# An attention loop's order on TensorE and VectorE, and the byte alignment of matmul operands

### What does this kernel compute?

```python
x = x + attention(x)   # 32 query heads, 8 key/value heads, d 128, 512 cached keys in pages + 128 new ones
x = x + lora_linear(x) # x W^T + 0.5 (x A[label]) B^T
x = x + mixture(x)     # x W^T + 2 * sum over top 2 of 8 experts of gated rank-16 terms
x = x + swiglu_lora(x) # 512 -> 1376 -> 512, a rank-16 LoRA per batch on gate, up and down

def attention(x):
    q, k, v = project(x)                    # q: 32 heads, k and v: 8 heads
    q, k = rope(rmsnorm(q)), rope(rmsnorm(k))
    s = q @ concat(k_cache[pages], k).T / sqrt(128)
    p = softmax(where(valid, s, -1e30))
    return (p @ concat(v_cache[pages], v)).reshape(...) @ Wo.T
```

### Which lines change?

Four edits:

1. DVE calls `w_high` before `mask_min(n, 2)` instead of after `normalise(n, 2)` and `make_mask`, the extra one of step 0 too.
2. DVE calls `kt_low(n+1)` before `pt_low(n, 1)` instead of after it.
3. PE deals the 12 matmuls of `project_out` as 2, 8 and 2: two before `transpose_p(n, 1)`, eight between it and `transpose_p(n, 2)`, and two after that. Before it was 9 between the two and 3 after the second. The order of the 12 among themselves is the same.
4. `spare` is 64 bytes per partition wider, `seq_i` and `seq_f` (64 bytes together) stand at the end of the attention's tensors, and `own_rows` is 128 bytes per partition instead of 24, of which the same 24 are used.

```diff
-        spare = sb("spare", [P, 16])
+        spare = sb("spare", [P, 32])
...
-        seq_i = sb("seq_i", [P, B], I32, where=att)
-        seq_f = sb("seq_f", [P, B], where=att)
         w_raw = sb("w_raw", [P, 2, PW], where=att)
...
         rsum = sb("rsum", [P, REP], where=att)
+        seq_i = sb("seq_i", [P, B], I32, where=att)
+        seq_f = sb("seq_f", [P, B], where=att)
...
-        own_rows = sb("own_rows", [P, QB + HB])
+        own_rows = sb("own_rows", [P, 32])
...
-            sp.dma_start(own_rows[:], t["own"]).then_inc(s_small, 16)
+            sp.dma_start(own_rows[:, 0:QB + HB], t["own"]).then_inc(s_small, 16)
...
                 normalise(n, 1)
+                if first:
+                    w_high(PIECES - 1, 1)
+                if w:
+                    w_high(n + PIECES, par)
                 mask_min(n, par, 2)
...
                 if n + 1 < B:
                     make_mask(n + 1)
-                if first:
-                    w_high(PIECES - 1, 1)
-                if w:
-                    w_high(n + PIECES, par)
                 if not first:
                     o_low(n - 1)
                 pt_low(n, 0)
                 mask_min(n, par, 3)
                 if nxt:
                     qt_low(n + 1)
+                    kt_low(n + 1)
                 pt_low(n, 1)
-                if nxt:
-                    kt_low(n + 1)
                 normalise(n, 3)
...
-            def project_out(n, heads):
-                if heads[0] == 0:
+            def project_out(n, begin, end):
+
+                if begin == 0:
                     pe.wait_ge(o_lo, n + 1)
                     pe.wait_ge(w_lo, (n // B) * PIECES + PIECES)
                 at = group_at(n) + WWO
-                for h in heads:
-                    last = product(pe, misc_ps, lambda k: o_pair[:, k, h, :],
-                                   lambda k: w_pair[:, k, ds(at + h * HID, HID)], h == 0, h == REP - 1)
-                if heads[-1] == REP - 1:
+                for i in range(begin, end):
+                    h, (j, k) = i // 3, ((0, 0), (0, 1), (1, 0))[i % 3]
+                    last = pe.matmul(misc_ps, o_pair[:, j, h, :], w_pair[:, k, ds(at + h * HID, HID)],
+                                     start=i == 0, stop=i == 3 * REP - 1)
+                if end == 3 * REP:
                     last.then_inc(wo_done, 1)
...
+                if not first:
+                    project_out(n - 1, 0, 2)
                 transpose_p(n, 1)
                 if not first:
-                    project_out(n - 1, (0, 1, 2))
+                    project_out(n - 1, 2, 10)
                 transpose_p(n, 2)
                 if not first:
-                    project_out(n - 1, (3,))
+                    project_out(n - 1, 10, 12)
```

More of the change, by code:

```diff
@@ L1204, in _ @@
             values(NT - 1, 1, False)
-            project_out(NT - 1, range(REP))
+            project_out(NT - 1, 0, 3 * REP)
             def transpose4(bank, src):
```

### What did one profiled run look like?

One profiled execution on the slowest core, in us unless ns is written; L12 is line 12 of the kernel. 1 busy time (PEld: TensorE's weight loads), 2 busy tenths in 40 slices (PEclk: granted clock), 3 DMA queues, 4 the chain that ended last, 5 costly groups with the idle time before them and its releaser, 6 DMA issues.

```text
span 1507.2 us, 26831 instructions
## 1 busy us (share of the span) xinstructions
PE 1437.8 (95%) x8204; PEld 1244.5 (83%) x8204; DVE 1168.6 (78%) x2236; ACT 854.9 (57%) x2044; POOL 755.0 (50%) x730
## 2 busy tenths in 40 slices
PE   2899999999999999999999999999998899899999
PEld 2788888888888888888888888888886677788887
DVE  4788888888888888888888888888887555554544
ACT  1566666666666666666666666666664222443332
POOL 5555556555555656555655555565442002354442
PEclk9899999999999999999999999999999799999999
DMA  4422222222222222222222222221315500343341
GB/s 124 138 64 64 62 75 61 61 65 65 64 72 66 60 64 65 64 66 74 60 61 65 65 64 75 62 52 47 119 40 154 98 25 1 99 124 116 104 123 68
DMA packets 110031, 112.89 MB, mean 75 GB/s; under 512 B 38560, under 2 KB 79264, under 8 KB 109632
## 3 DMA queue, kind: packets, MB, share of 16 engines
q1 hardware_dynamic: 109888, 111.17, 26.2%
HBM read 108.26 MB, written 7.86 MB: 77 GB/s over the span
## 4 chain that ended last, share of the span: by engine, by line
PE 72%; DVE 19%; issue 7%; DMA 1%; ACT 1%; POOL 1%; SPq 0%; POOLq 0%; DVEq 0%
PE banks L293 21%; PE banks L295 20%; PE banks L294 20%; PE banks L1145 8%; DVE pt_pair L777 3%; DVE k_sin L765 3%; DVE q_cos L758 3%; DVE kv_raw L771 2%; DVE w_pair L823 2%; DVE o_pair L777 1%; DVE k_cos L765 1%; DMA w_raw<-in_w_att 1%; PE banks L1332 1%; PE banks L1318 1%; PE banks L1210 1%
## 5 line engine op out<-in xcount | busy, mean ns | idle before, releaser
L616 ACT ACTIVATE prob<-prob,nbias 128x640 f32<-128x640 f32 x256 | 210.2, 822 | 168.5 <-DVE nbias L801 168.4
L801 DVE CUSTOM_DVE_ANT_0 prob<-banks,mask,q_rs 128x640 f32<-128x640 f32 x256 | 219.7, 875 | 66.2 <-PE banks L295 66.1
L777 DVE TENSOR_TENSOR pt_pair<-banks,pt_pair 128x640 fp32r<-128x640 f32 x256 | 209.5, 818 | 61.3 <-ACT pt_pair L612 61.2
L612 ACT ACTIVATE pt_pair<-banks 128x640 fp32r<-128x640 f32 x256 | 179.4, 701 | 62.1 <-PE banks L1145 62.1
L1145 PE MATMUL banks<-ident,prob 128*128 128x128 f32 x1280 | 184.2, 275 | 19.2 <-DVE pt_pair L777 19.2
L811 DVE TENSOR_SCALAR prob<-prob,rsum 128x640 f32<-128x640 f32 x256 | 192.9, 753 | 9.1
L293 PE MATMUL banks<-w_pair,x_pair 128*128 128x256 f32 (+1 forms) x512 | 179.0, 350 | 21.1 <-POOL w_pair L451 21.1
L1145 PEld LDWEIGHTS banks<-ident,prob 128*128 128x128 f32 x1280 | 150.7, 141 | 49.8 <-issue 31.8
L294 PE MATMUL banks<-w_pair,x_pair 128*128 128x256 f32 (+1 forms) x512 | 173.7, 339 | 0.0
L295 PE MATMUL banks<-w_pair,x_pair 128*128 128x256 f32 (+1 forms) x512 | 173.6, 339 | 0.0
L293 PE MATMUL banks<-kt_pair,qt_pair 128*128 128x320 f32 x512 | 164.9, 322 | 2.3 <-DVE kt_pair L777 2.2
(11 more groups left out here) (190 smaller groups left out, 3740.8 us busy)
## 6 DMA issues: line engine op xcount, KB each, us to landing
kv_raw<-in_kv SPq DMA_DIRECT2D x1024, 32.0 KB, 1.7
w_raw<-in_w_att SPq DMA_DIRECT2D x64, 320.0 KB, 3.1
w_raw<-in_fw SPq DMA_DIRECT2D x66, 256.0 KB, 3.5
x_raw<-in_xT SPq DMA_DIRECT2D x64, 256.0 KB, 3.2
fb_all<-in_gu_b SPq DMA_DIRECT2D x32, 176.0 KB
fb_raw<-fb_all SPq DMA_DIRECT2D x22, 256.0 KB, 4.1
acc<-in_x SPq DMA_DIRECT2D x1, 2048.0 KB, 10.5
w_raw<-in_w SPq DMA_DIRECT2D x2, 1024.0 KB, 5.6
```

The lines of the kernel that those rows point to most:

```text
L612: act.activation(pt_pair[:, 0, h].rearrange("p c n -> p (c n)"), pt_ps, ACT.Copy).then_inc(pt_hi, 1)
L616: act.activation(prob[:, h, :], prob[:, h, :], ACT.Exp, bias=nbias[:, h:h + 1], scale=-1.0, accum_out=psum_row[:, h:h + 1]).then_inc(exped, 1)
L777: dve.tensor_tensor(pair[1], src, pair[0].bitcast(F32), ALU.subtract).then_inc(lo_sem, 1)
L801: dve.tensor_tensor_reduce(out=prob[:, h, :].rearrange("p (a n) -> p a n", a=2), in0=score_ps[h % 2][:, :, 0:HALF], in1=mask[:, n % B, :]. ...
```

### How fast was the old version?

| what | value |
|---|---|
| runs | 1509.75 us median of 3 (1506.15 to 1510.91) |
| profiled execution | 1509.0 us; its span 1507.2 us; mean granted clock 0.989 |
| PE busy | 1437.8 us (95% of the span), 8204 matmuls |
| DVE busy | 1168.6 us (78%) |
| ACT busy | 854.9 us (57%) |
| POOL busy | 755.0 us (50%) |
| DMA | 112.89 MB, 26.2% of 16 engines on the main queue |
| chain that ended last | PE 72%, DVE 19%, issue 7% |

### What did the forecast say?

TensorE was taken to bound the kernel, idling in the attention loop at a hole set by DVE's chain. Steady steps 17.6 plus mask steps 3.1, alignment 0, gave 20.7: 1509.0 - 20.7 = 1488.3 us, range 1473 to 1497.

### Faster or slower?

New time over old: 0.9853, so faster.

| what | before | after |
|---|---|---|
| runs, side by side on one chip | 1507.95 us median of 4 (1504.76 to 1510.91) | 1485.72 us median of 4 (1484.76 to 1486.96) |
| ratio, 95% interval | | 0.9853 (0.9829 to 0.9878) |
| profiled execution, its span | 1509.0, 1507.2 us | 1484.76, 1483.0 us |
| mean granted clock | 0.989 | 0.992 |

Faster by 22.2 us by the medians, where 20.7 had been forecast. The page of the kernel after: the busy line, and the first line of the chain that ended last.

What follows compares the result with a forecast made beforehand.

Steps and rivals of the forecast that it cites:

- w_high: Attention loop: moved into DVE's 0.96 wait before mask_min(n,2), it leaves DVE's chain, pt_low(n,0) ending at 718.74 instead of 719.06.
- ACT is what is late next: Attention loop: DVE gains 0.32 up to pt_low(n,0), after which o_low and pt_low(n,0) wait for ACT's o_high and pt_high(n,0).
- Mask steps: Steps that also build a mask on DVE: hole of 0.78 cut to 0.34, seven steps, together 3.1 us.
- Output projection and `kt_low`: Two matmuls ahead close the hole before transpose_p(n,1); with kt_low ahead of pt_low(n,1), 0.03 stays before transpose_p(n,2).
- kt_low takes the place of the 0.26 for which DVE waited: DVE before pt_low(n,1): kt_low fills its 0.26 wait and the 0.32 gained, so pt_low(n,1) starts at 720.80.
- Rival 2: Hole moves on to transpose_p(n,3), normalise(n,3) held by x_low, or to transpose_p(n,2): 0.16 per step, 9 back, 1497; chance 0.1.
- Rival 3: Slower: POOL's q_sin holds w_high in its new place; hole of 0.85 instead of 0.39, +26, 1535; chance 0.04.
- Rival 4: The hole before transpose_p(n,1) was set by ACT, not DVE, so the edit gains little: 1506 to 1509; chance 0.02.
- Rival 1: Alignment counts: w_pair's matmuls in the loop speed up once aligned, 1488 - 14 = 1474; chance 0.17.
- alignment term: Operand addresses in the loop and later stages: taken as 0, between bounds of -14 and +2 us.
- upper bound of 14: w_pair's 512-column matmuls down from 0.2326 to 0.226: 10 us over 64 steps, plus 3.5 for gate and up.
- the same rate shows at both kinds of address: Reason for alignment at 0: the down projection, all operands off, goes at 0.228 with 512 columns, like aligned values matmuls.

Runs made afterwards that it cites:

- e3_whigh_only: Kernel before with only w_high moved up ahead of mask_min(n, 2); deal 9/3, kt_low and addresses as before: 1489.1 us, ratio 0.9871.
- e5_no_ktlow: Kernel before with w_high moved up and the deal 2/8/2, kt_low left behind pt_low(n, 1), addresses of before: 1505.21 us, ratio 0.9983.
- e15_whigh_ktlow: Kernel before with w_high and kt_low moved up, the deal left at 9/3, addresses of before: 1502.65 us, ratio 0.9957.
- e7_whigh_held: Kernel after with w_high one place later, behind mask_min(n, 2), where POOL's q_sin is running: 1504.44 us, ratio 0.9976 against the kernel before.
- e1_align_only: Kernel before with the memory changes alone (spare, seq_i and seq_f, own_rows): 1502.23 us against 1506.89, ratio 0.9968.
- e6_all_off64: Kernel after with everything behind ident moved 64 bytes off a multiple of 128: 1487.54 us, ratio 0.9862 against the kernel before.
- e12_off16: Kernel after with everything behind ident moved 16 bytes off a multiple of 128: 1487.05 us, ratio 0.9854 against the kernel before.
- e2_order_only: Kernel after with the addresses of before, so only the three order changes: 1488.85 us, ratio 0.9877 against the kernel before.
- e4_out_only: Kernel before with only the output projection dealt 2/8/2; DVE's order and addresses of before: 1505.62 us, ratio 0.9987.

### Why was the prediction right?

**w_high.** Forecast 0.36 per steady step (0.39 - 0.03), measured 0.34, and `e3_whigh_only` shows it is this edit's (0.32 by itself). The reading of the earlier trace rows held: the hole was the width of DVE's chain, and `w_high` the one part of it that nobody waited for. "ACT is what is late next" held too: ACT's o_high ends at 702.91 + 0.60 = 703.51 in the step shown, and DVE's o_low starts 0.04 behind it, at 703.55. transpose_p(n, 2) comes 2.45 behind transpose_p(n, 1)'s start, on the forecast to the hundredth.

**Mask steps.** Forecast 0.44 per step, with PE 0.31 later at transpose_p(n, 2) than in a steady step; measured 0.43 and 0.31. The sum counted seven of them, 3.1 us; the six behind step 0 gave 2.3, and step 0's 1.0 can't be told from its scatter. Late steps: forecast nothing, measured 0.02 each.

**Output projection and `kt_low`.** Forecast as harmless together, and they are (17.16 against 17.17). But the step "kt_low takes the place of the 0.26 for which DVE waited" gave only half of the reason. Its worth is that normalise(n, 3) gets away before POOL's `x_low`. The prediction had this at 721.8 against 722.2, 0.4 ahead; the trace after has 708.07 against 708.44, 0.37 ahead. That each of the two edits by itself would lose the quarter microsecond was not worked out; the sum put both at nothing and did not say that one is the other's cover. That the sum came out is in this part luck: either one left out would have cost nearly the whole gain (`e5_no_ktlow`, `e15_whigh_ktlow`).

**Rival 2** (the hole moves on) did not come true in the change, and its mechanism is real: `e5_no_ktlow` has it, at 0.25 per step where the rival priced 0.16, since project_kv is late behind it as well as transpose_p(n, 3). The change lies 0.37 us of start time away from it.

**Rival 3** (slower, `w_high` held by `q_sin`): after has `w_high` done 0.39 before `q_sin` starts. In `e7_whigh_held` it does meet `q_sin`, and is held 0.14 only. The rival's price, 0.46 per step, supposed `w_high` to start just behind `q_sin`'s start; one place later it meets only its end. That case has not been run, so its price is neither shown nor excluded; 1535 was not near. **Rival 4** (the hole was set by ACT) is excluded by `e3_whigh_only`, which moves nothing of ACT's and closes the hole.

**Rival 1 and the alignment term.** This is the term that was mis-sized: 0 in the sum. Beside the old order the runs show 4.7 (`e1_align_only`, interval 3.0 to 6.6), of which its trace has 2.2 in the loop, 0.9 in the feed-forward block and 0.2 to 0.5 between them. Beside the new order the traces show less, 0.3 in the loop and the same in the rest. The upper bound of 14 took `w_pair`'s distance from start to start down to that of the values matmuls, 0.226; it came down from 0.2327 to 0.2292 with `x_pair`, half of it, and the 256-column matmuls of project_kv got slower by as much time. By the prediction's own tests, "the feed-forward stage gets shorter by a microsecond or more" was just not met (0.9); "spacing still 0.233" was wrong, and so was "the down projection's too unchanged". The failed step is "the same rate shows at both kinds of address". It rests on one reading of four distances, 0.228. Over its whole trace the down projection went at 0.2299 before and at 0.2286 after, so it was not at the full rate; and the rows were sorted by one operand's address, where for `w_pair` and `x_pair` the pair counts.

By the rule of the Trainium skill that the prediction weighed ("SBUF — State Buffer", section "Specifications (TRN2)", lines of 16 bytes), a shift by a multiple of 16 bytes costs nothing, as the prediction read it. For a shift of everything together the runs agree (`e6_all_off64` and `e12_off16`, within 1.8 us of after); for a shift of `w_pair` by 64 against `x_pair` the rate differs (0.2327 against 0.2292), and there the measurement decides. The 24 bytes of `own_rows` are no multiple of 16, so this reading did not cover the feed-forward block's part of the change.

**The total.** 20.7 forecast for the order. Measured with the order alone, 18.0 (`e2_order_only`, by ratio 16.0 to 21.1), and with the addresses 22.2 (18.4 to 25.8). The median of after lies 2.6 below the forecast of 1488.3. By the traces the loop gave 20.1 instead of 20.7, with step 0's doubtful 1.0 in it, and the feed-forward block 0.9 that the sum did not have. The rest lies mostly in the clock of blocks two and three: the forecast was made against an execution of 1509.0 with 0.93 there.

### What carries over to other kernels?

Find the one step variant that lacks the suspected instruction (here the late steps without `w_high`). Its hole was missing there, moving that instruction into the engine's wait was worth nearly the whole hole here, and this was all that the order brought. The same steps tell of an edit by itself: the deal alone made them 0.25 longer. Edits that each delay another engine's operand may only be harmless together, so time each alone before keeping them, and look at which of two engines starts first where they hold each other up: 0.3 us of start time decides over 0.8 of length. When operands' addresses are compared, sort the rows by the pair and not by one of them, take means over the whole trace and not over four distances, and add up the stage, since a gain in one shape can be a loss in the next.

### What did the runs show of the hardware?

- Matmuls of 512 columns of `w_pair` with `x_pair` (float32r, 2.4 GHz level) go every 0.2292 us when both have the same offset from a multiple of 128 bytes (0, 64 or 16 alike), and every 0.2327 when one is 64 off the other. Those of 256 columns do the reverse, 0.126 to 0.127 and 0.123, and the two stages together take the same time.
- The down projection's matmuls go every 0.2286 with both operands at 0, 64 or 16, and every 0.2299 where both are 24 bytes further on; which part of the offset counts was not tried.
- A DVE tensor_scalar of 128x640 takes 0.55 alone and 1.35 if a POOL tensor_tensor of 128x512 started 0.3 ahead of it (normalise(n, 3) and `x_low`, in before, `e3_whigh_only`, `e4_out_only` and `e5_no_ktlow`). Started ahead of the POOL operation it keeps its 0.55, and that operation takes longer than its 1.29: 1.35 when DVE is 0.37 ahead (after), 1.64 when it is 0.05 ahead (`e15_whigh_ktlow`). `w_high`, 0.49 alone, takes 0.63 when it meets the last 0.28 of one (`e7_whigh_held`). The order of start decides, and the loss falls on the second; this agrees with what the prediction cited on the shared ports.
- The hold is not additive: where `w_high` took it in `e7_whigh_held`, the operation behind it went from 0.83 to 0.68.
